# Attention on eight cores: one key tile of every second head pair raised by GpSimd instead of ScalarE, and ScalarE's other orders changed

### Which function is being tuned?

```python
x = x + 0.5 * _L0_ffn_ref(_layernorm(x), ...)
x = x + _L0_attn_ref(_layernorm(x), ...)
x = x + 0.5 * _L0_ffn_ref(_layernorm(x), ...)
# attention: 16 heads of 64, low-rank additions to the projections
qkv = x @ W + b + x @ A @ Bm * SCALING
attn = softmax(einsum('bhnd,bhmd->bhnm', q, k) * HEAD_DIM ** (-0.5))
out = einsum('bhnm,bhmd->bhnd', attn, v), projected like qkv
# feed-forward: three cycles of a small net that gives one coupling per row
gf = _global_net(x.mean(axis=1))
for _ in range(3):
    tf = sigmoid(gelu(gelu(gelu(out @ w1) @ w2) @ w3) @ w4)
    out = out + (0.1 + adaptive_range * (0.7 * gf + 0.3 * tf - 0.5) * 2.0) * _twist(out)
```

### Which lines change?

For each even head pair pp from 0 to 28, the last key tile of pair pp + 2 is scored ahead, at step 13 of pair pp, into that pair's free PSUM area. VectorE copies the scores to SBUF as an exponent to base 2, scaled and with the bias, GpSimd computes 2 to that power into one buffer PG, and TensorE uses PG in pair pp + 2 right behind its tile 14. ScalarE has 497 exponentials left of 512. In those even pairs the parts of the output projection stand at steps 6 and 11, not 8 and 12, and GpSimd's additions of the bias are spread between its pows. Apart from that, ScalarE's order in f1, in the projections and at the start of f2 is changed, and so is the place of the steps low 2 and low 3.

```diff
+POWS = {pp: pp + 2 for pp in range(0, 30, 2)}
+LOG2E = 1.4426950408889634
+WPF = ("xq0", "xq1", "pk", "wpf")
+EXPS = [(pp, kt) for pp in range(NPP) for kt in range(KT) if not (kt == KT - 1 and pp in POWS.values())]
+NA = len(EXPS)
...
 
 def net(s, c, fill=((), (), ())):
@@ -63,10 +68,11 @@
         for b in (0, 1):
             for i in range(half, 8, 2):
                 yield "mv", b, i
+                if half and b and i == 3:
+                    yield "low", 2
                 if half and b and i in (1, 5):
                     yield ("selk" if i == 1 else "selq"), 0
     for b in (2, 3):
-        yield "low", b
         for p in range(CH):
             yield "mk", b, p
             if b == 2 and p in (2, 6):
@@ -77,6 +83,8 @@
                 yield "selk", b
         for i in range(8):
             yield "mv", b, i
+            if b == 2 and i == 4:
+                yield "low", 3
             if i == 3:
                 yield "selq", b
...
-TAIL = {8: (1, 1, 1, 1, 2, 2, 2, 2, 2), 9: (1, 1, 2, 2, 3, 11), 10: (1, 1, 1)}
+TAIL = {8: (1, 1, 1, 1, 2, 2, 2, 2, 2), 9: (1, 1, 2, 2, 3, 13), 10: (1, 1, 1)}
+LATE = 2
...
@@ -172,6 +181,8 @@
     gaps = [[]] * 9
     if f == "f1" and t in TAIL:
         gaps = [[]] * (9 - len(TAIL[t])) + list(tail_fill(t))
+        if t == NSL + 1:
+            gaps[8] = gaps[8][:-LATE]
     for c in range(3):
         if 0 <= t - 1 - c < NSL:
             yield from net(t - 1 - c, c, gaps[3 * c:3 * c + 3])
...
             if (t - 3, 2) == LAST:
                 yield from [("he", 0), ("he", 1)]
+                if f == "f1":
+                    yield from list(tail_fill(NSL + 1))[-1][-LATE:]
                 if f == "f2":
                     yield from [("pc", NSL - 2, 0), ("pc", NSL - 2, 1)]
...
@@ -192,7 +205,7 @@
         else:
             if t < NSL:
                 yield from [("v", t, 0), ("v", t, 1)]
-            if f == "f1" and 0 <= t - 4 < NSL:
+            if f == "f1" and 0 <= t - 4 < NSL - 2:
                 yield from [("n2ap", 2 * t - 8), ("n2ap", 2 * t - 7)]
...
-        yield from net(0, 0, ([("ap", 9)], [("ap", 10)], [("g", 2, 0, 0)]))
-        yield from [("ap", 11), ("g", 2, 0, 1), ("v", 2, 0), ("ap", 12), ("ap", 13)]
-        yield from net(1, 0, ([("ap", 14)], [("v", 2, 1)], [("ap", 15)]))
+        yield from net(0, 0, ([], [("ap", 9), ("ap", 10)], [("g", 2, 0, 0)]))
+        yield from [("ap", 11), ("g", 2, 0, 1), ("v", 2, 0)]
+        yield from net(1, 0, ([], [("v", 2, 1), ("ap", 12)], [("ap", 13), ("ap", 14), ("ap", 15)]))
         yield "gc",
...
         yield from net(0, 2, ([], [("g", 1, 2, 0)], [("g", 1, 2, 1)]))
-        yield from [*net(2, 1), ("g", 4, 0, 0), ("g", 3, 1, 0), ("g", 3, 1, 1), ("g", 4, 0, 1)]
-        yield from [*net(1, 2), ("v", 4, 0), ("v", 4, 1), ("n2ap", 0), ("n2ap", 1)]
+        yield from [*net(2, 1), ("g", 4, 0, 0)]
+        yield from net(1, 2, ([], [("v", 4, 0)], []))
+        yield from [("g", 3, 1, 0), ("g", 3, 1, 1), ("v", 4, 1), ("g", 4, 0, 1), ("n2ap", 0), ("n2ap", 1)]
...
         yield from [*net(1, 0), ("g", 2, 0, 0)]
-        yield from [*net(0, 1), ("g", 1, 1, 0), ("g", 1, 1, 1), ("g", 2, 0, 1), ("v", 2, 0), ("v", 2, 1)]
+        yield from net(0, 1, ([], [("v", 2, 0)], []))
+        yield from [("v", 2, 1), ("g", 1, 1, 0), ("g", 1, 1, 1), ("g", 2, 0, 1)]
...
     if f == "f1":
-        yield from list(mid_order())[len(HEAD):]
+        rest = list(mid_order())[len(HEAD):]
+        yield from [*rest[:3], ("n2ap", 12), ("n2ap", 13), *rest[3:10], ("n2ap", 14), ("n2ap", 15), *rest[10:]]
...
+    PG = kb("PG", [128, 2 * QBL], BF16, 206)
+    pg_in = [kb("pg_in%d" % i, [128, 2 * QBL], F32, o) for i, o in enumerate((56, 70))]
...
         dve.tensor_copy(biasP[:], PS[0:128, LOWB:LOWB + H // 2]).then_inc(sem("bound"), 1)
+        dve.drain()
+        dve.tensor_scalar_mul(bias2[:], biasP[:], LOG2E)
...
+    PARTS_POW = {6: (0, 1, 2, 3), 11: (4, 5, 6, 7)}
+    POW_AT = 13
...
+    def pe_score(pe, pp, kt, banks):
+        qb, p = divmod(pp, CH)
+        ko = p * QBL + (kt % 4) * 128
+        for h in range(2):
+            mm = pe.matmul(PS[0:128, banks + 512 * h:banks + 512 * h + QBL], KB[kt // 4][64 * h:64 * h + 64, ko:ko + 128],
+                           QB[qb][64 * h:64 * h + 64, p * QBL:(p + 1) * QBL],
+                           start=True, stop=True, tile_position=(64 * h, 0))
+        return mm
+
+    def pe_values(pe, pp, kt, probs, before):
+
+        p, o = pp % CH, pv_bank(pp)
+        for h in range(2):
+            v = kt * D + (2 * p + h) * 64
+            pe.matmul(PS[64 * h:64 * h + 64, o:o + QBL], vals[:, v:v + 64], probs[:, h * QBL:(h + 1) * QBL],
+                      start=(kt == 0), stop=(kt == KT - 1), tile_position=(0, 64 * h))
+        if kt == 1 and pp >= 9:
+            pe.wait_ge(sem("p_ev"), pp - 8)
+        if kt % 2 == 1:
+            for i in range(4):
+                mm = pe.matmul(PS[32 * i:32 * i + 32, o + 512:o + 512 + QBL], ones_c[:, 0:32],
+                               (before, probs)[i // 2][:, (i % 2) * QBL:(i % 2 + 1) * QBL],
+                               start=(kt == 1), stop=(kt == KT - 1), tile_position=(0, 32 * i))
+        if kt == KT - 1:
+            mm.then_inc(sem("t_pv"), 1)
+
     def pe_attn(pe):
         pe.wait_ge(sem("ev"), 24 * NQB)
         pe.wait_ge(sem("bound"), BD_BIAS)
-        for g in range(NPP * KT + 2):
+        for g in range(NA + 2):
             if g >= 2:
                 pe.wait_ge(sem("t_exp"), g - 1)
-            if g < NPP * KT:
-                pp, kt = divmod(g, KT)
-                qb, p = divmod(pp, CH)
-                s0 = 1024 * (g % 2)
-                for h in range(2):
-                    ko = p * QBL + (kt % 4) * 128
-                    mm = pe.matmul(PS[0:128, s0 + 512 * h:s0 + 512 * h + QBL],
-                                   KB[kt // 4][64 * h:64 * h + 64, ko:ko + 128],
-                                   QB[qb][64 * h:64 * h + 64, p * QBL:(p + 1) * QBL],
-                                   start=True, stop=True, tile_position=(64 * h, 0))
-                mm.then_inc(sem("t_st"), 1)
+            if g < NA:
+                pe_score(pe, *EXPS[g], 1024 * (g % 2)).then_inc(sem("t_st"), 1)
             if g < 2:
                 continue
-            pp, kt = divmod(g - 2, KT)
-            p = pp % CH
+            pp, kt = EXPS[g - 2]
             if kt == 0:
                 if pp >= 2:
                     pe.wait_ge(sem("t_norm"), pp - 1)
@@ -1323,22 +1362,12 @@
                     pe.wait_ge(sem("wb"), 2 * pp)
                 if pp and gs_of(pp - 1) is not None:
                     pe.wait_ge(sem("gcv"), gs_of(pp - 1) + 1)
-            o = pv_bank(pp)
-            for h in range(2):
-                v = kt * D + (2 * p + h) * 64
-                pe.matmul(PS[64 * h:64 * h + 64, o:o + QBL], vals[:, v:v + 64],
-                          PT[(g - 2) % 4][:, h * QBL:(h + 1) * QBL], start=(kt == 0), stop=(kt == KT - 1),
-                          tile_position=(0, 64 * h))
-            if kt == 1 and pp >= 9:
-                pe.wait_ge(sem("p_ev"), pp - 8)
-            if kt % 2 == 1:
-                for i in range(4):
-                    h = i % 2
-                    mm = pe.matmul(PS[32 * i:32 * i + 32, o + 512:o + 512 + QBL], ones_c[:, 0:32],
-                                   PT[(g - 3 + i // 2) % 4][:, h * QBL:(h + 1) * QBL],
-                                   start=(kt == 1), stop=(kt == KT - 1), tile_position=(0, 32 * i))
-            if kt == KT - 1:
-                mm.then_inc(sem("t_pv"), 1)
+                if pp - 1 in POWS:
+                    pe.wait_ge(sem("w_in"), list(POWS).index(pp - 1) + 1)
+            pe_values(pe, pp, kt, PT[(g - 2) % 4], PT[(g - 3) % 4])
+            if kt == KT - 2 and pp in POWS.values():
+                pe.wait_ge(sem("w_pow"), list(POWS.values()).index(pp) + 1)
+                pe_values(pe, pp, KT - 1, PG, PT[(g - 2) % 4])
             if kt == TASK and pp:
                 pe.wait_ge(sem("t_norm"), pp)
             if kt == TASK and pp < CH:
@@ -1351,11 +1380,34 @@
                 if pp == CH:
                     pe.wait_ge(sem("wb"), 2 * CH)
                 pe_proj(pe, pp - CH, free_bank(pp) + 512, parts(pp)[kt])
+            if kt == POW_AT and pp in POWS:
+                if pp < CH:
+                    pe.wait_ge(sem("wb"), 2 * pp + 2)
+                else:
+                    pe.wait_ge(sem("p_ev"), pp - 7)
+                pe_score(pe, POWS[pp], KT - 1, free_bank(pp)).then_inc(sem("w_st"), 1)
+    def dve_pow(dve, pp):
+
+        i, o, p = list(POWS).index(pp), free_bank(pp), POWS[pp] % CH
+        if i:
+            dve.wait_ge(sem("w_pow"), i)
+        dve.wait_ge(sem("w_st"), i + 1)
+        dve.tensor_scalar(pg_in[pp >= CH][:], PS[0:128, o:o + 1024], 0.125 * LOG2E, bias2[:, p:p + 1], ALU.mult, ALU.add
+                          ).then_inc(sem("w_in"), 1)
+
+    def pool_pow(pool, pp):
+
+        i = list(POWS).index(pp)
+        if i:
```

(37 more changed lines are left out.)

### What did one profiled run look like?

One profiled execution on the slowest core, in us unless ns is written; L12 is line 12 of the kernel. 1 busy time (PEld: TensorE's weight loads), 2 busy tenths in 40 slices (PEclk: granted clock), 3 DMA queues, 4 the chain that ended last, 5 costly groups with the idle time before them and its releaser, 6 DMA issues.

```text
span 1407.9 us, 23499 instructions; the slowest of 8 cores (1380.7 to 1407.9 us)
## 1 busy us (share of the span) xinstructions
PE 1249.6 (89%) x7938; PEld 579.2 (41%) x7938; DVE 754.6 (54%) x1453; ACT 900.3 (64%) x1169; POOL 114.4 (8%) x125
## 2 busy tenths in 40 slices
PE   4878799999978999888899999999999988899984
PEld 2445456654333334222223332333323344666652
DVE  3554877765332201355556556666666643566773
ACT  2545455554243222999999999999999343465544
POOL 3100000112010000000100001000000100011011
PEclk9979888888988999999999999999999999999997
DMA  9994367774570000400101131113111554266542
GB/s 192 214 152 81 75 121 121 150 132 98 86 164 16 1 0 1 150 1 1 45 24 53 38 68 39 39 38 68 38 39 38 105 140 71 51 149 147 121 120 106
DMA packets 178275, 115.88 MB, mean 82 GB/s; under 512 B 144096, under 2 KB 158176, under 8 KB 177648
## 3 DMA queue, kind: packets, MB, share of 16 engines
q1 hardware_dynamic: 152016, 58.23, 20.8%
q0 software_dynamic: 26144, 56.15, 17.6%
HBM read 68.79 MB, written 25.17 MB: 67 GB/s over the span
## 4 chain that ended last, share of the span: by engine, by line
PE 54%; ACT 23%; issue 9%; DVE 5%; DMA 5%; DVEq 2%; SPq 1%; ACTq 0%; POOL 0%; POOLq 0%
ACT PT L1362 19%; PE PS L577 11%; PE PS L617 10%; PE PS L1113 8%; PE PS L1310 4%; PE PS L1271 4%; PE PS L1329 4%; PE PS L1126 3%; PE PS L628 3%; DMA f2hT<-f2hb 2%; PE PS L1337 2%; PE PS L1138 1%; DVEq L795 1%; DVE st L794 1%; DMA f1hT<-f1hb 1%
## 5 line engine op out<-in xcount | busy, mean ns | idle before, releaser
L1362 ACT ACTIVATE PT<-PS,biasP 128x1024 bf16<-128x1024 f32 x512 | 520.1, 1159 | 16.0 <-PE PS L1310 15.9
L1310 PE MATMUL PS<-Q,K 64*128 64x512 bf16 x1024 | 200.7, 382 | 43.1 <-ACT PT L1362 39.8
L1329 PE MATMUL PS<-PT,vals 128*64 128x512 bf16 x1024 | 208.7, 404 | 0.6 <-ACT PT L1362 0.6
L1310 PEld LDWEIGHTS PS<-Q,K 64*128 64x128 bf16 x1024 | 57.4, 92 | 176.0 <-issue 175.8
L1373 DVE RECIPROCAL rec<-rec 64x512 f32<-64x512 f32 x32 | 107.1, 3345 | 3.3 <-issue 0.5
L617 PE MATMUL PS<-f1hT,wcn 128*128 128x256 bf16 x768 | 103.3, 302 | 4.0 <-DMA f1hT<-f1hb 2.1
L1329 PEld LDWEIGHTS PS<-PT,vals 128*64 128x64 bf16 x1024 | 56.1, 106 | 116.9 <-issue 116.9
L577 PE MATMUL PS<-f1wcn,XT 128*128 128x512 bf16 x384 | 103.2, 415 | 0.0
L1337 PE MATMUL PS<-PT,ones_c 128*32 128x512 bf16 x1024 | 102.4, 390 | 0.0
L577 PE MATMUL PS<-f2wcn,XT 128*128 128x512 bf16 x384 | 93.1, 384 | 4.3 <-ACT f2uv L736 4.3
L617 PE MATMUL PS<-f2hT,wcn 128*128 128x256 bf16 x768 | 90.9, 278 | 4.8 <-DMA f2hT<-f2hb 4.6
(11 more groups left out here) (223 smaller groups left out, 1556.7 us busy)
## 6 DMA issues: line engine op xcount, KB each, us to landing
f1xl<-xs POOLq DMA_DIRECT2D x22, 512.0 KB, 7.2
x1d<-f1xl POOLq DMA_DIRECT2D x16, 512.0 KB, 7.8
xr<-x1d SPq DMA_DIRECT2D x16, 512.0 KB, 3.5
x2d<-xr SPq DMA_DIRECT2D x16, 512.0 KB, 3.3
f2xl<-x2d POOLq DMA_DIRECT2D x16, 512.0 KB, 5.1
y<-f2xl POOLq DMA_DIRECT2D x16, 512.0 KB, 4.0
wpf<-Wpj SPq DMA_DIRECT2D x4, 1024.0 KB, 11.0
f1wcn<-cw POOLq DMA_DIRECT2D x2, 1024.0 KB, 17.1
```

What stands on the lines that cost most here:

```text
L1310: mm = pe.matmul(PS[0:128, s0 + 512 * h:s0 + 512 * h + QBL], KB[kt // 4][64 * h:64 * h + 64, ko:ko + 128], QB[qb][64 * h:64 * h + 64, p * ...
L1329: pe.matmul(PS[64 * h:64 * h + 64, o:o + QBL], vals[:, v:v + 64], PT[(g - 2) % 4][:, h * QBL:(h + 1) * QBL], start=(kt == 0), stop=(kt == ...
L1362: act.activation(PT[g % 4][:], PS[0:128, s0:s0 + 1024], AF.Exp, bias=biasP[:, p:p + 1], scale=0.125).then_inc(sem("t_exp"), 1)
```

### How long did it take before?

| | |
|---|---|
| median of 3 runs | 1409.34 us (1408.86 to 1513.29) |
| profiled execution | 1409.44 us, its slowest core's span 1407.9 us |
| spans of the 8 cores | 1380.7 to 1407.9 us |
| TensorE busy | 1249.6 us, 89% |
| ScalarE (ACT) busy | 900.3 us, 64% |
| VectorE (DVE) busy | 754.6 us, 54% |
| GpSimd (POOL) busy | 114.4 us, 8% |
| first to last Exp of attention starts | 565.5 to 1099.3 us |

### What was expected?

ScalarE's exponentials were taken to set attention's pace. Taking 15.2 us off them and giving 5 back to TensorE gained about 10 us, the first stage's new order 7: 1409 - 10 - 7 = 1392 us, between 1379 and 1409 us.

### Did it help?

| | before | after |
|---|---|---|
| median | 1409.34 us | 3558.15 us (3509.84 to 3562.28) |
| ratio to the kernel before | | 2.50, 95% interval 2.45 to 2.55 |
| slowest core's span, profiled execution | 1407.9 us | 3553.7 us |
| GpSimd (POOL) busy | 114.4 us | 2562.8 us |
| ScalarE (ACT) busy | 900.3 us | 892.3 us |

The kernel became two and a half times as slow.

What follows compares the result with a forecast made beforehand.

Steps and rivals of the forecast that it cites:

- The price of pow: GpSimd in attention: no row shows pow; an add takes 2.35 us, and up to some 12 adds, 30 us, stays hidden.
- strongest case against: GpSimd in attention: pow takes 20 adds, 47 us, and the kernel ends near 1650 us; slower by over 2% had 0.11.
- 0.11 for slower: Whole kernel: the chance given to an end slower by over 2%; within 2% had 0.77, faster 0.12.
- the slower case: Attention: with a 47 us pow each of 15 cycles of two head pairs lasts about 49 us, not 32; chance 0.11.
- Attention's gain: Attention: 15 of 512 exponentials leave ScalarE, 15.2 us, less 5 us given back on TensorE; about 10 us gained.
- TensorE's bunched steps: Attention: neighbouring steps scoring and using the extra tile, 1.33 and 1.35 us, overrun ScalarE by 0.65 us; 5 us given back.
- The new orders: First stage: ScalarE's new order lets value evictions pass and shortens layer 3's wait; 7 us gained from both.
- two kinds of waits: First stage: TensorE's 6.7 us wait for a value eviction, and layer 3's 17.4 us for layer 2's activations.

### Why was the prediction wrong?

The cause is the length of GpSimd's pow: 163.2 us for a tile of 128x1024, 15 times, one after another. ScalarE's exponential of such a tile cost 1.02 us. The kernel went from 1409 to more than 3500 us. With the pow replaced by a subtraction of the same operands (1.89 us; the 15 tiles then hold no probabilities) and nothing else changed, it took 1368 us; with a pow over half the columns (81.9 us) it took 2166 us.

**The price of pow, the step that failed.** The prediction (1392 us) had one GpSimd duration, an add of 128x1024 at 2.35 us, and took a pow to be hidden as long as it costs no more than 12 adds, or 30 us, which it held for the likeliest case. It is 69 adds. The prediction said itself that no row showed this price, and its strongest case against was a pow of 20 adds and 1650 us. That was the right mechanism, with too small a number: the distance from 2.35 us was guessed, and the trace before held nothing that bounded it from above. The range stood on the guess, and 0.11 for slower was too little for a term without a row.

**The mechanism of the slower case, checked.** For a pow that does not fit, the prediction let each cycle of two head pairs last the pow and about 2 us more, in place of 32 us. In the first four pows of the changed kernel, in which VectorE has no long operation yet, the starts lie 164.8 us apart (163.2 + 1.6). The pow's length hardly varied (163.21 to 163.53 us), whatever VectorE did beside it. By the prediction's own sum the true price gives 15 x (163.2 + 2 - 32) = 1998 us more. Against the kernel with the subtraction the changed one lost 3510 - 1368 = 2142 us.

**A second effect that was not foreseen.** Most of the remaining 144 us is VectorE. While the pow of 1024 columns ran, VectorE's normalization of 128x1024 from SBUF to SBUF stood still until the pow ended: 145.2 us in place of 0.81. This lengthened a cycle from 165.5 to 177.7 us, because about 12 us of attention that would have run beside the pow ran behind it. With the normalization moved to ScalarE the kernel took 3403 us, 107 us or 3% less, though other VectorE operations were still held for a part of each pow. The profile's chain of waits after the change put 46% of the span on VectorE and 14% on the pow. It names the wait that ended last; that the pow ran through all of that stretch it does not say. With the pow over half the columns, which left VectorE free, TensorE waited for the pow's result instead, 713.0 us in 14 waits.

The Trainium skill, page SBUF — State Buffer, section "SBUF: two separate sides", says that VectorE and GpSimd share one pair of SBUF ports as an exclusive lock: a GpSimd operation and a VectorE operation in a two-port mode, or with two SBUF inputs, compete for it, and whichever starts first has it for the whole instruction while the other waits. The normalization's 145.2 us agree with that, if it ran in such a mode, which no row here shows. Not all runs agree: a tiny VectorE operation with two SBUF inputs was let go 82.3 us after the start of a 163.2 us pow, and the normalization ran at once in 0.81 us when it came 19.3 us after the start of a pow of 512 columns.

**Attention's gain, right.** The prediction took 15.2 us off ScalarE and gave 5 back to TensorE's bunched steps, 10 us net. With the pow replaced by the subtraction, attention lasted 524.5 us from first to last exponential against 534.0 with all 512 on ScalarE: 9.5 us. ScalarE's idle time in front of them grew from 16.7 to 20.4 us. The whole kernel's times differ by 7.0 us (1375.2 and 1368.2), which their spread does not tell from 10.

**The new orders, too small.** The prediction took 7 us, from 24 us of two kinds of waits. The new orders with no tile given to GpSimd took the kernel from 1397.6 to 1375.2 us, 22 us. The two kinds of waits gave 16.2 us on the two cores compared (one of each kernel), and a wait for a DMA took 5.9 of that back. Of the 18.4 us by which attention began earlier, TensorE's idle time gave 8.0 us (74.2 to 66.2) and the matmuls themselves 10.3 us: the same 2768 matmuls were busy for 465.8 us before and 455.5 after, at a mean granted clock of 0.94 and 0.97. The idle time is about what the prediction took; the faster matmuls it did not count, nor another 3.6 us behind attention's last exponential (307.0 and 303.4 us to the end). That the clock rose because the waits went is likely and not shown: in one run of the kernel before, with one order, the cores' clocks in this stretch lay between 0.89 and 0.95. Together with the exponentials, 29 us came where the prediction had 17, as the subtraction in the pow's place shows (1397.6 to 1368.2 us).

### What carries over to other kernels?

Work moved to another engine needs a duration of that very operation on that very engine; an add said nothing of a pow, which here cost 69 times as much. Where the trace has none, the range must hold the case that the operation does not fit its window, or one run that times the operation must come first. And when an engine seems to be the one that is late, ask what ran all through its wait: replacing that one operation by a cheap one of the same shape tells the cause from the place where it shows.

### What did the runs show of the hardware?

- GpSimd's tensor_tensor pow, float32 in and bfloat16 out, takes 163.2 us for 128x1024 and 81.9 us for 128x512, so 0.16 us for each column of 128; a subtraction of the same operands takes 1.89 us.
- While it runs over 1024 columns, VectorE's float32 to bfloat16 tensor_scalar from SBUF to SBUF and its negation of a bfloat16 tile wait until it ends (145.2 and 164.7 us in place of 0.81 and 0.68 where no pow runs). Operations with an input in PSUM, the reciprocal, the statistics and tensor_scalar of one column ran as before. An operation with two SBUF inputs of one column was released 82.3 us after the pow's start, about the time of 512 columns. A pow of 512 columns held neither the normalization (0.81 us) nor, 20 us after its start, the negation (0.69 us). Why the hold ends at different points no run here tells.
- TensorE's granted clock shows 0.5, its lower level of 1.2 GHz, in slices in which it mostly waits for a pow, and the first matmuls after a wait of 131 us took 0.61 to 0.64 us in place of 0.39 to 0.41.
